# A GAT block with an MoE FFN: two of the twelve one-hot tiles of a batch are built on VectorE instead of ScalarE

### What does this kernel compute?

```python
# attention, on xn = layernorm(x)
h = (xn @ W).reshape(N, 8, 32)
a_src = einsum('nhc,hc->nh', h, att_src)
a_dst = einsum('nhc,hc->nh', h, att_dst)
alpha = leaky_relu(a_src[src] + a_dst[dst], 0.2)
amax = segment_max(alpha, dst)
ex = exp(alpha - amax[dst])
attn = ex / (segment_sum(ex, dst)[dst] + 1e-16)
out = segment_sum(h[src] * attn[:, :, None], dst)
out = layernorm(elu(out.reshape(N, 256) + bias + xn)) * ln_scale + ln_bias
x = x + out
# feed-forward, on h = layernorm(x): top-1 of 8 experts, capacity 1.25 * T / 8
hmid = relu(einsum('ecd,edf->ecf', buf, w1) + b1)
ybuf = einsum('ecf,efd->ecd', hmid, w2) + b2
x = x + ybuf[idx, pos] * (prb * kept)
```

### Which lines change?

NA, the number of groups whose one-hot ScalarE builds, goes from 12 to 10. The two others are built on VectorE, each by one comparison of `iota_n` with a column of `drel`, in two new stages behind `bounded` and ahead of the exponentials' consumer `weigh([0])`; a new semaphore `d_oh` tells TensorE and ScalarE of them. The stage `blocks`, which loads the registers of a batch, moves from ahead of `presence` to ahead of `accumulate([0])`. `weigh` and `accumulate` get a few more increments of a semaphore of VectorE's own and a wait on its earlier sum.

```diff
--- before.py
+++ after.py
@@ -31,7 +31,7 @@
 RW = 8
 ES = 4
 NJ = SUB * UN
-NA = 12
+NA = 10
 NQ = 6
 PW = NJ // NQ
 PH = 4
@@ -575,8 +575,8 @@
             a_sc, a_mk, a_oh, a_so, a_ex, a_den, a_d, a_dist, a_one, a_f32 = (
                 sem2("a_" + n) for n in "sc mk oh so ex den d dist one f32".split())
             p_tr, p_oh, p_fm, p_nm, p_de, p_agg = (sem2("p_" + n) for n in "tr oh fm nm de agg".split())
-            d_tab, d_pre, d_drel, d_mk, d_scan, d_lm, d_mk5, d_c, d_mp, d_al, d_msg, d_sc, d_acc = (
-                sem2("d_" + n) for n in "tab pre drel mk scan lm mk5 c mp al msg sc acc".split())
+            d_tab, d_pre, d_drel, d_mk, d_oh, d_scan, d_lm, d_mk5, d_c, d_mp, d_al, d_msg, d_sc, d_acc = (
+                sem2("d_" + n) for n in "tab pre drel mk oh scan lm mk5 c mp al msg sc acc".split())
             ZT = 7
             bias1 = sb2("bias1", [P, D])
             s_bias = sem2("s_bias")
@@ -734,6 +734,7 @@
                     act.activation(ohb[:, r % 2, NJ - NA:NJ, :], dist[:, :, :], ACT.Relu, scale=-1.0, bias=1.0).then_inc(a_one, 1)
 
                 def one_hots_f32(t, r, n):
+                    act.wait_ge(d_oh, t + 1)
                     act.wait_ge(a_one, t + 1)
                     wait_for(act, p_agg, NQ * (t - 1))
                     act.copy(oh[:, r % 2], ohb[:, r % 2]).then_inc(a_f32, 1)
@@ -773,7 +774,10 @@
 
                 def turn_oh(half):
                     def f(t, r, n):
-                        pe.wait_ge(a_one, t + 1)
+                        if half == 0:
+                            pe.wait_ge(d_oh, t + 1)
+                        if half == 1 or NA > NH:
+                            pe.wait_ge(a_one, t + 1)
                         wait_for(pe, a_oh, 2 * (t - 1) + half + 1)
                         for j in range(NH):
                             mm = pe.transpose(bOHb[half][:, j * P:(j + 1) * P], ohb[:, r % 2, half * NH + j, :], identb[:, :])
@@ -871,6 +876,18 @@
                 def last_marks(t, r, n):
                     wait_for(dve, p_nm, t)
                     dve.tensor_scalar(lmb[:, 0, :, HEADS], nl[:, :, 1], is_last_p[:, 0:1], None, ALU.max).then_inc(d_pre, 1)
+
+                def one_hot(j):
+                    def f(t, r, n):
+                        if j == 0:
+                            dve.wait_ge(d_drel, t + 1)
+                            wait_for(dve, p_nm, t - 1)
+                            wait_for(dve, a_f32, t - 1)
+                            wait_for(dve, p_oh, 2 * (t - 1))
+                        o = dve.tensor_scalar(ohb[:, r % 2, j, :], iota_n[:, :], drel[:, r % 2, j:j + 1], None, ALU.is_equal)
+                        if j == NJ - NA - 1:
+                            o.then_inc(d_oh, 1)
+                    return f
 
                 de = bDE[:, 0:NJ * 16].rearrange("p (j c) -> p j c", c=16)
 
@@ -1005,7 +1022,7 @@
                                 dve.wait_ge(a_ex, t + 1)
                                 if isinstance(t, int) and t == 0:
                                     dve.wait_ge(s_bias, 32)
-                                    own(dve, gate_dve)
+                                own(dve, gate_dve)
                             wait_for(dve, p_agg, NQ * (t - 1) + (u + 1) * NQ // UN)
                             own(dve, gate_dve)
                             g = Gf2[:, bass.ds(off[u], SUB * ROW)].rearrange("p (a g) -> p a g", g=GC)[:, :, 0:HC]
@@ -1028,8 +1045,8 @@
                         for u in us:
                             if u == 0:
                                 dve.wait_ge(d_sc, t + 1)
-                            else:
-                                dve.wait_ge(d_acc, UN * t + u)
+                            wait_for(dve, d_acc, UN * t + u)
+                            own(dve, gate_dve)
                             dve.wait_ge(p_agg, NQ * t + (u + 1) * NQ // UN)
                             own(dve, gate_dve)
                             a = acc[:, bass.ds(b[u] * ROW, ROW)]
@@ -1042,11 +1059,11 @@
 
                 slots(dve, NBATCH, EIR, [
                     (0, edge_marks), (0, scan_marks), (2, with_dst), (2, alpha), (2, less_max), (2, bounded),
-                    (0, shift_bias),
-                    (2, weigh([0])), (3, accumulate([2])), (2, weigh([1])), (2, weigh([2])), (1, blocks), (1, presence), (2, zeroed), (2, rescale),
+                    (0, one_hot(0)), (0, one_hot(1)), (0, shift_bias),
+                    (2, weigh([0])), (3, accumulate([2])), (2, weigh([1])), (2, weigh([2])), (1, presence), (2, zeroed), (2, rescale),
                     (1, candidates), (0, scan), (1, of_superstep), (1, with_adst), (0, last_marks), (1, leaky), (1, running), (1, final),
                     (1, before), (1, node_max_part(0)), (1, change), (1, node_max_part(1)), (1, node_max_part(2)), (0, last_max),
-                    (1, node_max_part(3)), (0, last_max_part(0)), (2, accumulate([0])), (0, last_max_part(1)),
+                    (1, node_max_part(3)), (0, last_max_part(0)), (1, blocks), (2, accumulate([0])), (0, last_max_part(1)),
                     (2, accumulate([1])), (0, last_max_part(2)), (0, last_max_part(3))])
 
         ti = tabs[:, 0:NT]
```

### What does the profiler show before the change?

The page is one execution under the profiler, slowest core; times in us unless marked ns, Lnnn a source line. Parts: engine busy times, 40 slices in busy tenths (PEclk is TensorE's granted clock), DMA queues, the critical chain, the costliest instruction groups (busy, mean ns, idle before and its releaser), DMA issues. The chain is left out here.

```text
span 1787.2 us, 42846 instructions
## 1 busy us (share of the span) xinstructions
PE 1418.5 (79%) x11515; PEld 1062.5 (59%) x11515; DVE 1245.3 (70%) x4032; ACT 1020.3 (57%) x2827; POOL 926.2 (52%) x992
## 2 busy tenths in 40 slices
PE   5815878777878777887777777859459999999997
PEld 4614666666656666666656666429437666676665
DVE  6445988888888887988788877898725354453534
ACT  3565878777878787887788786236711211212121
POOL 0175777777777777777777772340023222323211
PEclk9957999999999988999999998975569999999999
DMA  6353444444444444444444442614776333313300
GB/s 214 109 149 87 110 110 108 108 110 109 109 110 109 108 110 109 108 110 109 108 110 108 110 109 48 200 36 97 142 199 201 101 83 105 101 45 111 90 0 8
DMA packets 136381, 192.49 MB, mean 108 GB/s; under 512 B 53461, under 2 KB 103488, under 8 KB 136124
## 3 DMA queue, kind: packets, MB, share of 16 engines
q0 software_dynamic: 46400, 128.83, 26.9%
q1 hardware_dynamic: 89276, 62.03, 13.0%
q10 hardware_dynamic: 576, 0.39, 0.1%
HBM read 164.75 MB, written 35.61 MB: 112 GB/s over the span
## 5 line engine op out<-in xcount | busy, mean ns | idle before, releaser
L663 POOL DMA_INDIRECT G<-table,srcs x784 | 750.7, 958 | 253.5 <-issue 192.4
L809 PE MATMUL bank<-x_sb,oh 128*128 128x264 f32 x1968 | 541.7, 423 | 21.8 <-DVE x_sb L1013 20.7
L809 PEld LDWEIGHTS bank<-x_sb,oh 128*128 128x128 f32 x1968 | 384.6, 206 | 109.3 <-issue 41.2
L1013 DVE TENSOR_TENSOR x_sb<-G,bank 128x1024 f32<-128x1024 f32 x246 | 292.2, 1215 | 56.8 <-ACT bank L693 50.3
L1616 ACT ACTIVATE G<-bank,b1s 128x465 f32<-128x465 f32 (+1 forms) x128 | 85.7, 669 | 382.8 <-PE bank L1589 382.8
L725 ACT ACTIVATE dist<-iota_n,drel 128x128 bf16<-128x128 f32 x984 | 296.7, 397 | 0.0
L1557 POOL DMA_INDIRECT out<-ohT,tabs x64 | 67.5, 1055 | 281.9 <-DVE ohT L1669 269.2
L1549 POOL DMA_INDIRECT acc<-rows_d,tabs x64 | 65.0, 1015 | 186.3 <-POOLq L1058 132.3
L771 PE MATMUL bank<-ident,scm 128*96 128x128 f32 x82 | 25.8, 315 | 141.9 <-ACT scm L687 116.9
L1036 DVE TENSOR_TENSOR acc<-acc,bank 128x264 f32 x246 | 104.9, 426 | 44.3 <-PE bank L809 25.3
L1634 DVE COPY oh<-bank 128x512 f32<-128x512 f32 x32 | 20.7, 686 | 164.9 <-PE bank L1579 164.8
(11 more groups left out here) (262 smaller groups left out, 2387.7 us busy)
## 6 DMA issues: line engine op xcount, KB each, us to landing
G<-table,srcs POOLq DMA_INDIRECT x784
acc<-in_L_ffn_w SPq DMA_DIRECT2D x8, 1024.0 KB, 7.5
table<-hrow SPq DMA_DIRECT2D x49, 132.0 KB, 1.7
rows_d<-G SPq DMA_DIRECT2D x7, 899.5 KB, 12.4
out<-rows_d SPq DMA_DIRECT2D x1, 6250.0 KB
rows_d<-acc SPq DMA_DIRECT2D x6, 1024.0 KB, 8.4
G<-in_x SPq DMA_DIRECT2D x3, 1664.0 KB, 17.3
w1f<-in_L_ffn_w SPq DMA_DIRECT2D x4, 1024.0 KB, 5.5
```

What stands on the lines that cost most here:

```text
L663: pool.indirect_dma_start(Gf2[:, o:o + ROW], None, table, bass.IndirectOffsetOnAxis(srcs[:, w * SUB + j:w * SUB + j + 1], 0)).then_inc(s_g ...
L809: mm = pe.matmul(bAG[(r + u) % 2][:, 0:ROW], oh[:, r % 2, j, :], W[:, j * ROW:(j + 1) * ROW], start=(s == 0), stop=(s == SUB - 1))
L1013: dve.tensor_tensor(W4[:, u * SUB:(u + 1) * SUB].rearrange("p s h g -> p (s h) g")[:, :, 0:HC], g, e.unsqueeze(2).to_broadcast([P, SUB * H ...
```

### How fast was the old version?

| | |
|---|---|
| time, median of 3 runs (lowest, highest) | 1788.91 us (1788.35, 1789.64) |
| profiled execution | 1788.91 us, span 1787.2 us, mean granted clock 0.908 |
| busy, share of the span | PE 79%, DVE 70%, ACT 57%, POOL 52% |
| busy in 400 to 650 us of the span | PE 197.92, DVE 209.58, ACT 199.97, POOL 189.66 of 250.00 us |
| row fetches of GpSimd | 784; the last one starts at 1088.50 us |
| first work behind the edge loop | 1133.04 us |

### Did it help?

New time over old: 1.0244, so slower.

The changed kernel takes 1833.07 us (median of 4 runs, 1830.33 to 1835.08), the kernel before 1789.28 us on the same chip: a ratio of 1.0244, 95% interval 1.0226 to 1.0262. It is 44 us slower, and far outside the predicted range.

A forecast was written before the change was run, and what follows sets the result against it. GpSimd's row fetches, 12.0 us a batch, were taken to bound the edge loop. Only the drain counted: up to 1.5 us more from VectorE, up to 1 us less from ScalarE, about +0.3 us, 1789.2 us, range 1786.3 to 1793.0.

The forecast's parts named there:

- GpSimd's fetches, 12.0 us for a batch: Edge loop: 9.6 row fetches a batch, one every 1.26 us, set the time, not the engines that the change touches.
- the spare time: Edge loop: the other engines' pipeline takes 10.8 us a slot against 12.0 us of fetches, leaving 1.2 us a batch.
- The 0.3 us of idle time between two fetches: GpSimd in the edge loop: of 1.26 us per fetch 0.95 us is busy, the rest its own issue.
- What ScalarE saves: ScalarE, each batch: two of twelve passes over dist and a sixth of the relu, some 0.85 us, inside the spare time.
- the term for the increments and the register load: Slot, ahead of accumulate: the added increments and the register load may cost 0.1 to 0.4 us a slot.
- The forecast slot of "at most 11.4 us": Pipeline slot of the changed kernel: at most 11.4 us, below the 12.0 us of a batch's fetches.
- strongest way to a slower kernel: Edge loop: comparisons or register load slow fetches or push slots over 12.0 us; 0.1 us a batch makes 8 us, 1797 us.
- the forecast had 0.45 us: VectorE, each batch: two added comparisons of 128 columns take 0.45 us, where it stands 0.56 us for the exponentials.

### Why was the prediction wrong?

**The main cause.** VectorE loads six registers for each batch, and that takes 0.81 us of its sequencer. Before, the load stood behind the last weigh of a batch and ran while two weighs took 2.3 us of the engine. The change put it between short instructions, where VectorE stands idle for it: 1.27 us ahead of the first accumulate of a batch instead of 0.20, and 1.15 us with the move alone. The changed kernel took 1833.07 us, 44 us more than the 1789.28 before. With only this stage put back, and one-hots, waits and increments as changed, it took 1790.86 us beside 1789.03 of the kernel before (ratio 1.0011), so 42 of the 44 us need this move. The move alone costs 17 us; the added waits and increments bring most of the rest, once the move is there. In a kernel with two such loads a batch, both in the new place made it 1872.89 us and both in the old one 1793.60, beside 1794.63 us of the kernel before.

**Right: GpSimd's fetches, 12.0 us for a batch, set the time of the edge loop before, and what stays within the spare time costs nothing.** With the two one-hots and the added waits but the load in its old place, 158 to 159 fetches started in 200 us, as before, the work behind the last one took 44.6 us (44.5 before), and the ratio was 1.0011. The 0.3 us of idle time between two fetches is not all GpSimd's own issue, as the prediction had it: between 200 and 1000 us of the kernel before, 39 of 193 us are put down to waits for SyncE, none over 0.3 us, and the rate is the same. What ScalarE saves (busy time in a batch, (296.7 - 248.8 + 121.6 - 104.1) / 82 = 0.80 us) came to nothing, as forecast; ScalarE waits for VectorE instead.

**Wrong: the term for the increments and the register load, "0.1 to 0.4 us a slot"** (a slot is the work of the four engines' pipeline for one batch). The load alone makes the gap ahead of the first accumulate 0.7 to 0.95 us longer (0.91 to 1.15 us instead of 0.20; the median of 80 slots is 1.14), and the waits and increments add 0.10 to 0.12 us at each of two places that the timeline shows: up to 1.2 us together. The trace of the kernel before had the price: 82 loads of VectorE's sequencer with a median of 809 ns, and none of it seen as idle time only because of what ran above it. The Trainium skill (DMA: Bandwidth & Descriptors, section Latency and other measured facts) gives about 600 ns as the floor of such a load; this trace agrees, with 803 ns as its smallest on VectorE in the changed kernel and 742 on ScalarE. The prediction took an operation that left no gap for one that costs little.

**Wrong: the spare time, "10.8 us for a slot", 1.2 us below the fetches.** That slot was read behind the last fetches, and slots in the loop carry more. In the kernel before the shift of the bias rows (L841, 0.43 us) stands in about every second one, and three times between 200 and 1000 us VectorE stood 3.0 to 3.5 us ahead of the first instruction of a slot for "issue", as the loop over 16 batches turned. Where it then catches up with the fetches, a slot of the kernel before takes 11.3 to 11.4 us (first instruction of five slots):

```profile
905.90 0.18 DVE L857 TENSOR_TENSOR nl<-ei 128x24 f32<-128x24 int32 x1
...
917.18 0.18 DVE L857 TENSOR_TENSOR nl<-ei 128x24 f32<-128x24 int32 x1
...
928.62 0.17 DVE L857 TENSOR_TENSOR nl<-ei 128x24 f32<-128x24 int32 x1
...
939.88 0.18 DVE L857 TENSOR_TENSOR nl<-ei 128x24 f32<-128x24 int32 x1
...
951.26 0.18 DVE L857 TENSOR_TENSOR nl<-ei 128x24 f32<-128x24 int32 x1
```

From 12.0 us for a batch's fetches I estimate the spare time as 0.6 to 0.7 us a slot, less what the turns take, and not 1.2. The move alone agrees with it: it made up to 0.95 us more of gap and only 17 us / 82 = 0.2 us more of time a batch. The forecast slot of "at most 11.4 us" became 12.55 in the middle of the changed kernel, and 12.73 on the mean of 202 to 991 us (62 slots; 12.08 in the kernel before). The sum for it does not come out either: 10.8, 0.45 and 0.4 us make 11.65, or 11.2 if the one-hots wholly fill a wait; both are below 12.0, so this slip did not decide. A stretch that has no fetches is free of their limit, but it isn't a sample of the loop.

**Why the parts do not add up.** The move alone cost 17 us, with the one-hots 18, with the waits and increments 41, with both 44; waits, increments and one-hots without the move cost 2. Within the spare time an addition is free, beyond it every tenth of a microsecond costs 82 tenths. On top of the move, the waits and increments added 25 us of idle time ahead of accumulate and 24 us of time. Without the move they (with the one-hots) also made that idle time longer, 58.7 us instead of 44.3, but the spare time took it up. That is the mechanism that the prediction named as its strongest way to a slower kernel, a slot pushed over 12.0 us; it was priced at 0.1 us a batch and came to over 0.5.

**How it shows in time.** The ring of 12 windows that GpSimd fetches into hides a slow pipeline at first. With the move alone the fetches went on at their rate up to 800 us (then 156 instead of 159 in 200 us), the last at 1090.1 us (1088.5 before), and the lag came out behind them: 56.6 us to the end of the loop instead of 44.5. In the changed kernel the fetches fell from 159 to 150 in 200 us between 400 and 800 us, and the loss is 26.7 us at the last fetch and 16.2 behind it.

**The one-hots.** A comparison of 128 columns took 0.29 us, the median of 164, and two of them 0.60 us in the slot looked at, where the forecast had 0.45 us. They filled the time in which VectorE had stood for the exponentials: the idle time ahead of all weighs fell from 56.8 to 12.3 us.

```profile
L887 DVE TENSOR_SCALAR ohT<-iota_n,drel x164: 273/286/535, 95.8 to 1143.3; 128x128 bf16<-128x128 f32 x164
```

The Trainium skill (SBUF — State Buffer, section Who interferes with whom) says that a tensor_scalar can, if its operands meet certain conditions, enter a mode that takes the port pair shared with GpSimd, and that GpSimd is then starved of port time for generating its descriptors. No such cost shows here: 164 of them came in, and the median of a fetch went from 949 to 948 ns.

### What carries over to other kernels?

Look at the sequencer's own rows (register loads, moves) before moving one: here an operation of 0.8 us left no gap because a long instruction ahead of it hid it, and the place to keep such a one is behind a long instruction, not between short ones. Measure the spare time of a pipeline in the loop that repeats, with its turn and its every-second-slot work, not in its drain. Where two limits lie within 1 us of each other, sum everything that a change adds to the second one before calling any part free, and look at the end of the loop too, as a ring of buffers shows the loss late.

### What did the runs show of the hardware?

A load of six registers from SBUF holds the sequencer of VectorE 0.81 us (0.75 us on ScalarE), and what stood behind it on VectorE did not start meanwhile: two in a row made a gap of 1.98 us, one a gap of 1.15, none 0.20. Behind two weighs of 2.3 us the same two loads cost no time (ratio 0.9995). The added increment and wait ahead of an accumulate lengthened the gap there by about 0.1 us, with the load moved (1.15 to 1.27 us, 0.17 to 0.27) and with the load in its old place (0.20 to 0.30, 0.17 to 0.27). Whether that costs time was up to the spare time of the slot: 24 us in the first kernel, and 2 us, together with the one-hots, in the second. Of two loads into the same registers with no reader between them only one is in the trace, and no run here shows why.
